# Expert indices spread over partitions through DRAM instead of by TensorE, with another order of maxima, value products and score tiles

### What does this kernel compute?

```python
h = _layernorm(x) * (1 + cb) + sb
q = (h @ w_q).reshape(b, n, HEADS, DIM_HEAD).transpose(0, 2, 1, 3)
k = (h @ w_k).reshape(b, n, HEADS, DIM_HEAD).transpose(0, 2, 1, 3)
gates = sigmoid((h @ w_gate).reshape(b, n, HEADS, EXPERTS).transpose(0, 2, 1, 3))
sel = argmax(gates, axis=-1)
gm = one_hot(sel, EXPERTS) * gates
values = einsum('bhne,ehdk,bnd->bhnk', gm, value_experts, h)
sim = where(causal_mask, lowest, einsum('bhid,bhjd->bhij', q * SCALE, k))
out = einsum('bhij,bhjk->bhik', softmax(sim), values)
out = einsum('bhne,ehkd,bhnk->bhnd', gm, output_experts, out)
x = x + gb * out.sum(axis=1)
```

### What does the change do?

The transposes of `sel`, the copy on ScalarE and the spreading products go. Instead, eight DMAs per batch store `sel`, number by number, into a DRAM tensor with one row per head, and eight more (two for each pair of heads) read a row back into 64 partitions each. They go into slots of the split queries and keys that have served by then, and VectorE reads the index there, in SBUF, rather than in PSUM. The row of maxima of each head is sent by the same queue, behind the stores.

In the same change, the order of work is altered. Head 0 takes its key tiles in the order that begins with tile 4, whose score goes to another PSUM bank; the wait for the last picks of the value stage stands now behind its first score tile. Maxima, value products and scores of the heads come in another order on TensorE, and VectorE puts the first half of the outputs of the head before between the maxima of the next. The mask of chosen experts of the next batch is made behind the output sum and not ahead of it. ScalarE makes its split of the queries earlier.

```diff
 MAX_ORDER = [4, 0, 5, 1, 6, 2, 7, 3]
-KEY_ORDER = [0, 4, 1, 5, 2, 6, 3, 7]
+KEY_ORDER = [[4, 0, 5, 1, 6, 2, 7, 3]] + [[0, 4, 1, 5, 2, 6, 3, 7]] * (H - 1)
...
 HEAD_ORDER = (
-    ("values", (0, 1, 2)), ("max", (0,)), ("score", (0,)), ("max", (1, 2)), ("score", (1,)), ("max", (3,)),
-    ("score", (2,)), ("max", (4,)), ("score", (3,)), ("max", (5,)), ("score", (4,)), ("max", (6,)), ("score", (5,)),
-    ("max", (7,)), ("values", (3, 4, 5)), ("score", (6, 7)), ("row", ()), ("values", (6, 7)),
+    ("max", (0, 1)), ("values", (0, 1, 2, 3, 4)), ("max", (2, 3)), ("score", (0,)), ("values", (5,)), ("score", (1,)),
+    ("max", (4,)), ("score", (2,)), ("max", (5,)), ("score", (3,)), ("max", (6, 7)), ("score", (4, 5)),
+    ("values", (6, 7)), ("row", ()), ("score", (6, 7)),
 )
-SECOND_ORDER = (("values", (0, 1, 2, 3, 4, 5)),) + tuple(
-    step for step in HEAD_ORDER if step[0] != "values") + (("values", (6, 7)),)
+SECOND_ORDER = (
+    ("max", (0, 1)), ("values", (0, 1, 2, 3, 4, 5)), ("max", (2, 3)), ("score", (0, 1)), ("max", (4,)), ("score", (2,)),
+    ("max", (5,)), ("score", (3,)), ("max", (6, 7)), ("score", (4, 5)), ("values", (6, 7)), ("row", ()), ("score", (6, 7)),
+)
 LAST_ORDER = (
...
 FIRST_ORDER = (
-    ("score", (0,)), ("max", (0, 1)), ("score", (1,)), ("max", (2,)), ("score", (2,)), ("max", (3,)), ("score", (3,)),
-    ("max", (4, 5)), ("score", (4,)), ("max", (6, 7)), ("score", (5, 6, 7)), ("row", ()),
+    ("score", (0, 1)), ("max", (0, 1)), ("score", (2,)), ("max", (2,)), ("score", (3,)), ("max", (3, 4)), ("score", (4,)),
+    ("max", (5,)), ("score", (5,)), ("max", (6, 7)), ("score", (6, 7)), ("row", ()),
 )
...
         gb_ready = sem("gb_ready", 1)
-        selT_ps = sem("selT_ps", 1)
-        selT_ready = sem("selT_ready", 1)
+        sel_ready = sem("sel_ready", 1)
+        sel_stored = sem("sel_stored", 16 * H)
         oT_ps = sem("oT_ps", HP)
         oT_ready = sem("oT_ready", HP)
-        selB_ps = sem("selB_ps", HP)
+        selB_in = [sem(f"selB_in_{p}", 32) for p in range(HP)]
         z_ready = sem("z_ready", HP * E)
...
-        row_of_b = sb("row_of_b", [H, HP * 128], bf16)
...
-        selT_all, h2_hi = in_one_place("selT_all", [128, 2 * N], bf16, "h2_hi", [C, N], f32r)
-        h2T, h2_lo, selT = spare[:, 0:N], p_rounded[:, 0, N:2 * N], selT_all[0:H, 0:N]
+        h2_hi = sb("h2_hi", [C, N], f32r)
+        h2T, h2_lo = spare[:, 0:N], p_rounded[:, 0, N:2 * N]
         v_sb = sb("v_sb", [128, T, H, K + 1])
...
         v_lower = nc.dram_tensor("v_lower", [C, E, H * K], f32).ap()
+        sel_rows = nc.dram_tensor("sel_rows", [H, N], f32).ap()
         qk = sb("qk", [128, 2, HP, N])
...
             return bank(0 if h else 4)[0:T, 0:128]
+        def chosen(p):
+            return q_hl[:, 2, :] if p == 0 else k_hh[:, (p + 1) % 3, :]
...
+            def spread_experts(p):
+                for i in range(2):
+                    row = sel_rows[2 * p + i:2 * p + i + 1, :].broadcast_to([K, N])
+                    sp.dma_start(chosen(p)[i * K:(i + 1) * K, :].bitcast(f32), row).then_inc(selB_in[p], 16)
             def batch(b, load_next, again):
+                sp.wait_ge(sel_ready, upto(sel_ready, 1))
+                for h in range(H):
+                    sp.dma_start(sel_rows[h, :].rearrange("(t p) -> p t", p=128),
+                                 sel[:].rearrange("p (t h) -> p t h", h=H)[:, :, h],
+                                 allow_slow_non_contiguous=True).then_inc(sel_stored, 16)
                 for h in range(H):
...
                                  mrow[:, h % 2, :].bitcast(f32)).then_inc(maxrow_in, 16)
+                sp.wait_ge(sel_stored, upto(sel_stored, 16 * H))
+                sp.wait_ge(score_ps, upto(score_ps, T * (H - 2)))
+                spread_experts(0)
+                spread_experts(1)
+                sp.wait_ge(score_ps, upto(score_ps, T * (H - 1)))
+                spread_experts(2)
+                sp.wait_ge(score_ps, upto(score_ps, T * H))
+                spread_experts(3)
                 if again:
...
-                for n, j in enumerate(KEY_ORDER):
+                for n, j in enumerate(KEY_ORDER[h]):
                     pool.wait_ge(prob_ready, upto(prob_ready, T * h + n + 1))
...
                         upper_queries(n // 46)
-                    if n in (40, 42, 44):
+                    if n in (36, 38, 40):
                         act.wait_ge(proj_ready, upto(proj_ready, 4))
-                        upper_parts(2, n // 2 - 20)
+                        upper_parts(2, n // 2 - 18)
                 act.wait_ge(proj_ready, upto(proj_ready, 2 * HP))
...
                         act.wait_ge(av_ps, upto(av_ps, 2 * (h - 1)))
-                    for n, j in enumerate(KEY_ORDER):
+                    for n, j in enumerate(KEY_ORDER[h]):
+                        if n == 0 and 2 <= h + 1 < H:
+                            upper_queries(h + 1)
                         if n == 0 and 3 <= h + 2 < H:
...
                             upper_parts(h + 2, 2)
-                        if n == 5 and 2 <= h + 1 < H:
-                            upper_queries(h + 1)
-                        if h == H - 1 and n == 1:
-                            act.wait_ge(selT_ps, upto(selT_ps, 1))
-                            nc.scalar.activation(selT[:], bank(0, 2)[0:H], ACT.Copy).then_inc(selT_ready, 1)
...
                 v.tensor_reduce(top[:], lg[:], AX.X, ALU.max).then_inc(top_ready, 1)
+            def experts_ranked():
                 dve.wait_ge(top_ready, upto(top_ready, 1))
...
                 link(v.tensor_tensor(eq[:], eq[:], const("rank").unsqueeze(1).broadcast_to([128, T * H, E]), ALU.mult))
+            def experts_masked():
                 link(v.tensor_reduce(best[:], eq[:], AX.X, ALU.max))
-                v.tensor_scalar(sel[:], best[:], -1.0, float(E), ALU.mult, ALU.add)
+                v.tensor_scalar(sel[:], best[:], -1.0, float(E), ALU.mult, ALU.add).then_inc(sel_ready, 1)
                 link(v.tensor_tensor(mask[:], eq[:], best[:].unsqueeze(2).broadcast_to([128, T * H, E]), ALU.is_equal))
...
                         lower_queries(0)
-                    if n in (30, 50):
-                        lower_queries(1 + n // 50)
+                    if n in (33, 43):
+                        lower_queries(1 + n // 43)
                 v.memset(v_sb[:, :, :, K:K + 1], 1.0).then_inc(mask_ready, 1)
...
                 for h in range(1, H):
                     if h + 1 < H:
-                        maxima(h + 1, range(T))
-                    if h + 2 < H:
-                        lower_queries(h + 2)
-                    if h + 1 < H:
-                        max_row(h + 1)
+                        maxima(h + 1, (0, 1, 2))
                     if h == H - 1:
                         v.tensor_copy(gb_sb[:], modb[:, MOD_GB:MOD_GB + 1]).then_inc(gb_ready, 1)
...
                     heads_out(h - 1, 0)
+                    if h + 1 < H:
+                        maxima(h + 1, (3, 4, 5))
+                    if h + 2 < H:
+                        lower_queries(h + 2)
+                    if h + 1 < H:
+                        maxima(h + 1, (6, 7))
+                        max_row(h + 1)
                     heads_out(h - 1, 1)
...
                         dve.wait_ge(oT_ready, upto(oT_ready, p + 1))
-                        dve.wait_ge(selB_ps, upto(selB_ps, p + 1))
+                        dve.wait_ge(selB_in[p], upto(selB_in[p], 32))
                     if n >= Z_SLOTS:
                         dve.wait_ge(z_used, upto(z_used, n - Z_SLOTS + 1))
-                    v.scalar_tensor_tensor(z[:, n % Z_SLOTS, :], bank(4, 2), float(e), oT[:, p % 2, :],
+                    v.scalar_tensor_tensor(z[:, n % Z_SLOTS, :], chosen(p).bitcast(f32), float(e), oT[:, p % 2, :],
                                            ALU.is_equal, ALU.mult).then_inc(z_ready, 1)
...
                     experts_chosen()
+                    experts_ranked()
                     upto.ahead = 0
...
                     upto.ahead = 1
+                    experts_masked()
                     gate_values()
...
             rotated_back(0, 2)
-            v.tensor_copy(row_of_b[:].rearrange("h (p i k) -> h p i k", i=2, k=K),
-                          const("row_of", H).rearrange("h (p i k) -> h p i k", i=2, k=128)[:, :, :, 0:K])
             attended()
...
             experts_chosen()
+            experts_ranked()
+            experts_masked()
             gate_values()
...
-                    j = KEY_ORDER[n]
+                    j = KEY_ORDER[h][n]
                     if n >= 2:
...
                     dst, off = score_slot(j)
+                    if (h, n) == (0, 1):
+                        pe.wait_ge(val_first, upto(val_first, T))
+                        pe.wait_ge(val_picked, upto(val_picked, T * (E - 1)))
                     if n == 0:
...
-                    need = 1 + max(KEY_ORDER.index(j) for j in range(i + 1))
```

(15 more changed lines are left out.)

### What does the profiler show before the change?

The page is one execution under the profiler, slowest core; times in us unless marked ns, Lnnn a source line. Parts: engine busy times, 40 slices in busy tenths (PEclk is TensorE's granted clock), DMA queues, the critical chain, the costliest instruction groups (busy, mean ns, idle before and its releaser), DMA issues.

```text
span 1011.6 us, 19398 instructions
## 1 busy us (share of the span) xinstructions
PE 957.8 (95%) x8128; PEld 689.2 (68%) x8128; DVE 715.5 (71%) x1467; ACT 403.6 (40%) x518; POOL 220.2 (22%) x350
## 2 busy tenths in 40 slices
PE   6499899999999889999999989999999989999997
PEld 4487678874558668885547767887555867888543
DVE  4778777756777977756686887776667797775654
ACT  3363267432043257743014417753202523774100
POOL 2601443210001243430000134331001023432000
PEclk9699999999999999999999999999999999999999
DMA  9300000000300000000030000000020000000000
GB/s 253 118 1 1 1 2 2 3 2 1 104 21 1 0 2 3 2 2 1 0 105 22 1 1 2 3 3 2 1 84 4 18 0 1 2 2 3 2 1 21
DMA packets 15386, 20.17 MB, mean 20 GB/s; under 512 B 1346, under 2 KB 14019, under 8 KB 14659
## 3 DMA queue, kind: packets, MB, share of 16 engines
q1 hardware_dynamic: 15154, 18.54, 6.1%
q10 hardware_dynamic: 144, 0.39, 0.1%
HBM read 14.60 MB, written 4.19 MB: 19 GB/s over the span
## 4 chain that ended last, share of the span: by engine, by line
PE 84%; DVE 8%; ACT 4%; issue 2%; POOL 1%; DMA 0%; SPq 0%; DVEq 0%; ACTq 0%; POOLq 0%
PE PS L1177 22%; PE PS L1085 14%; PE PS L1066 14%; PE PS L1038 6%; PE PS L1104 5%; PE PS L1106 5%; PE PS L1105 5%; PE PS L1013 4%; PE PS L917 3%; ACT p_sb L569 3%; DVE v_sb L772 2%; DVE PS L747 2%; POOL v_lo L377 1%; PE PS L931 1%; PE PS L934 1%
## 5 line engine op out<-in xcount | busy, mean ns | idle before, releaser
L747 DVE CUSTOM_DVE_ANT_0 PS<-PS,causal_row 128x640 f32<-128x640 f32 (+7 forms) x256 | 191.7, 777 | 64.7 <-PE PS L1038 62.3
L1177 PE MATMUL PS<-qk,o_w 128*128 128x512 f32 x512 | 228.4, 595 | 0.1
L569 ACT ACTIVATE p_sb<-PS 128x1024 f32<-128x1024 f32 (+7 forms) x256 | 155.1, 646 | 165.5 <-PE PS L1066 162.8
L772 DVE COPY_PREDICATED v_sb<-p_sb,PS 128x512 f32<-128x512 uint32 x224 | 153.2, 740 | 36.5 <-PE PS L1106 32.5
L830 DVE SCALAR_TENSOR_TENSOR qk<-PS,qk 128x1024 f32<-128x1024 f32 x128 | 149.5, 1217 | 35.5 <-PE PS L1151 23.6
L1177 PEld LDWEIGHTS PS<-qk,o_w 128*128 128x128 f32 x512 | 94.1, 190 | 106.6 <-issue 100.5
L1085 PE MATMUL PS<-v_sb,p_sb 128*64 128x65 f32 x4608 | 151.8, 224 | 0.5
L1085 PEld LDWEIGHTS PS<-v_sb,p_sb 128*64 128x64 f32 x4608 | 140.9, 138 | 16.3 <-issue 14.7
L1066 PE MATMUL PS<-q_hl,k_hh 128*128 128x512 f32 (+3 forms) x384 | 122.3, 373 | 5.9 <-DVE v_sb L772 3.6
L397 POOL TENSOR_SCALAR_AFFINE_SELECT p_sb<-p_sb 128x128 f32<-128x128 f32 x256 | 74.8, 301 | 227.6 <-ACT p_sb L569 224.0
L1104 PE MATMUL PS<-v_hi,h_hi 128*128 128x512 f32 x256 | 104.9, 410 | 14.0 <-DVE v_sb L772 11.0
(11 more groups left out here) (142 smaller groups left out, 954.3 us busy)
## 6 DMA issues: line engine op xcount, KB each, us to landing
v_lo<-v_lower SPq DMA_DIRECT2D x3, 2048.0 KB, 7.8
x_sb<-x SPq DMA_DIRECT2D x4, 512.0 KB, 4.8
qk<-v_exp SPq DMA_DIRECT2D x1, 2048.0 KB, 11.4
o_w<-o_exp SPq DMA_DIRECT2D x4, 512.0 KB, 12.8
v_lower<-v_lo SPq DMA_DIRECT2D x1, 2048.0 KB, 6.2
out<-v_sb SPq DMA_DIRECT2D x4, 512.0 KB, 3.0
qk<-consts SPq DMA_DIRECT2D x1, 640.0 KB, 9.6
q_hm<-mrow SPq DMA_DIRECT2D x32, 4.0 KB
```

The costliest lines, as they stand in the source:

```text
L569: nc.scalar.activation(p_sb[:, h % 2, P_AT[j]:P_AT[j + 1]], src, ACT.Exp, scale=SCALE).then_inc(prob_ready, 1)
L747: v.tensor_tensor_reduce(keys_of, keys_of, causal_row[:, N - 128 * (t + 1):N], 1.0, -3e38, ALU.add, ALU.max, m8[:, h % 2, t:t + 1]).then_i ...
L772: v.copy_predicated(v_sb[:, t, :, 0:K], pick, tiles(value_slot(n), K)).then_inc(val_picked, 1)
L1177: last = mm(bank(i), o_w[:, n, :], z[:, n % Z_SLOTS, i * 512:(i + 1) * 512], start=n == 0, stop=n == HP * E - 1)
```

### What were the times without the change?

| what | value |
|---|---|
| median of three runs | 1013.17 us (1011.06 to 1013.69) |
| the profiled execution, its own time | 1013.32 us |
| its span in the profile | 1011.6 us |
| TensorE (PE) busy | 957.8 us, 95% |
| VectorE (DVE) busy | 715.5 us, 71% |
| ScalarE (ACT) busy | 403.6 us, 40% |
| GpSimd (POOL) busy | 220.2 us, 22% |
| chain of waits: PE, DVE, ACT | 84%, 8%, 4% |

### What happened to the run time?

Change in run time: -2.7%.

The changed kernel took 984.26 us (median of five runs, 982.54 to 985.29) against 1011.51 us (1010.33 to 1013.69) for the kernel before, run beside it: a ratio of 0.9725, 95% interval 0.9707 to 0.9743, or 27 us less where some 18 had been forecast. The profiled execution took 982.71 us.

A forecast was written before the change was run, and what follows sets the result against it. It took TensorE to set the pace, busy for 957.8 of 1011.6 us. Its terms, 12.4 + 3.0 + 2.5 = 17.9 us less, led to a forecast of 995.5 us, between 984 and 1008.

The forecast's parts named there:

- the sum: Whole kernel: 12.4 us for the spreading plus 3.0 and 2.5 us for two waits, 17.9 us less.
- the new order moves two waits: TensorE's waits at the second value product, 3.0 us, and at the first score tile, 2.5 us counted of 3.6.
- The two waits that were named: The second value product's wait for the mask, 3.0 us, and the first score tile's for the last pick, 2.5 us.
- the output sum ahead of the mask: At the second value product: it no longer waits for the output sum, 3.0 us in all.
- The spreading: On TensorE, eight transposes and four pairs of spreading products leave each batch: about 3.1 us, over four batches 12.4 us.
- the 3.1 that were counted: TensorE, per batch: 1.0 us for the transposes plus 4 x 0.53 us for pairs of spreading products.
- the stores stay hidden: DMA stores before the first score: 8192 single numbers per batch take 33 us, with 48 us available.
- VectorE's mask costs the same from SBUF as from PSUM: VectorE's multiplication by the mask goes on with the same elements, behind no listed wait of TensorE; no term.
- the order within the heads: Stage of heads: counted at nothing, as the row transposes wait only 3.8 us and other gaps are small.

### Why was the prediction right in direction and too small?

**The main cause was missing from the sum.** The larger part of the 27 us comes from the new order, not from the DMAs, and the largest single piece of it is that two subtractions of VectorE and GpSimd no longer meet. In the kernel before, GpSimd's subtraction for the keys began 0.1 us ahead of VectorE's for the queries, and VectorE's took 3.36 us for 1.22; TensorE then stood 2.3 us in each batch. With VectorE's subtractions alone moved the kernel before took 1001.80 us in place of 1011.17, and with GpSimd's alone moved 1001.31 us. With the old places put back in the changed kernel, the collision was back and cost 6.6 us. The Trainium skill, in "SBUF — State Buffer", section "Who interferes with whom", says that a VectorE instruction with two SBUF inputs contends with a GpSimd instruction that reads SBUF, and that the order of issue decides which of the two blocks the other; the 3.36 us beside 1.22 agree, and so does the run in which only GpSimd's instruction was moved. The changed kernel shows the other direction, which costs it nothing: there VectorE's subtractions start 0.05 to 0.16 us ahead of other GpSimd instructions in 24 cases and keep their 1.22 us, GpSimd's take about 1 us longer, its busy time rises from 220.2 to 243.2 us, and no wait of TensorE is for GpSimd.

**The failed step** was the sentence that the new order moves two waits, worth 5.5 us together: the moved subtractions stood in no term of the sum, so their 9.4 to 9.9 us, measured alone, were put at nothing without a reason. The list of TensorE's waits had an 11.0 us entry of the value products on VectorE's picks, longest 2.3 us, larger than any that I priced, and I took only the smaller ones for which I could name a line in the diff. The line was there: the places of two subtractions changed from 30 and 50 to 33 and 43. It looked like tidying.

**The two waits that were named** were sized well, by the starts in the two traces; no run took them alone. With the output sum ahead of the mask, the second value product started 0.70 us after the first instead of 1.86 us, in three batches: 3.5 us for the 3.0 forecast. The first score lost its wait of 1.07 us behind the last value product, and the second score tile took over 0.52 us of it, 2.2 us net in four batches for the 2.5 forecast.

**The spreading**, forecast at 12.4 us, gave 9.0 us alone in the old order (1002.22 us against 1011.17) and some 11 us in the new one (the order alone took 0.9837 of the kernel before, both together 0.9725). By the stages without a low clock it was 3.0 us a batch in the new order, close to the 3.1 that were counted, but made up otherwise. In the output stage the count was too low, 0.73 us a pair measured for the 0.53 that I had taken from the starts of neighbouring instructions. In the stage of heads it was too high, 0.86 us for 1.5: the prediction had all of it in stretches where TensorE never rests, but without the transposes the first score of head 7 stands 0.47 us in each batch, by its time for its row of maxima. In the old order, 2.8 us went back to another wait: the row of maxima of head 6 came late, and the first score, up to 1.2 us later, stood for it. In the changed kernel that score comes 3.4 us after the row is sent, not 2.6, and doesn't wait.

**That the stores stay hidden** was right. The estimate was 33 us by 65 ns a packet; the packets ran for 27 us, and 17 us were left before the first row of maxima was ready. That VectorE's mask costs the same from SBUF as from PSUM was right as well, 1220 ns against 1217.

**The sum**, with what was measured: 9 to 11 us for the spreading, 3.5 and 2.2 us for the named waits, and 9.4 to 9.9 us for the collision alone (6.6 when put back), makes 21 to 27 us. The pieces overlap through TensorE's clock. Before, the granted clock fell to 0.5 (1.2 of 2.4 GHz) for 3.4 us in three value stages, right behind the stand of 2.3 us; of the value stages with the collision, in all runs, 6 of 12 had such a fall, of the 20 without it none. After, it fell in three batches at the start of head 1's values, behind waits of 0.85 and 0.68 us. So one kind of fall went with the collision and another came, and the two cancel, about 1.5 us each time. The value stages' 21.4 us are thereby accounted for: 9.1 for TensorE's four stands, 4.6 for the three falls, 3.5 for the output sum and 4.3 for the first score's wait.

What stays open is the worth of the new order within the heads. The run that put the old one back left ScalarE's part changed, and by the 11.3 us that the scores then waited for ScalarE its 11 us are mostly that mismatch. By the traces of two batches without a low clock, the stage of heads was 0.1 to 0.3 us shorter when only the order was changed, with a wait of 0.5 us in it that had lain ahead of the stage before. That makes some 0.7 us a batch for the order within the heads, which the prediction had put at nothing; no run isolates it.

### What carries over to other kernels?

Before pricing what a change says that it does, take every entry of TensorE's waits that is larger than the terms of your sum and ask which line of the diff touches it, small changes of a place in the order included. An instruction whose longest time stands far above its median at the same shape, as 3359 ns above 1220 here, is worth a look at what runs on the neighbouring engine in that microsecond. A wait that a change removes has to be looked for again behind it, as a late transfer or a lower clock.

### What did the runs show of the hardware that was not expected?

VectorE's subtraction of 64x1024 numbers, both inputs in SBUF, took 1.22 us alone and 3.36 to 3.37 us when GpSimd's subtraction (2.4 us) had started just before it: 2.1 us more, of the 2.3 us that GpSimd's still had to run. The other way round, GpSimd's product with the gate, 1.04 us alone, took 2.08 us when VectorE's subtraction had started 0.05 us before it (the changed kernel, third batch):

```profile
555.55 1.22 DVE L785 TENSOR_TENSOR q_hl<-qk,q_hl 64x1024 fp32r<-64x1024 f32 x1
...
555.60 2.08 POOL L438 TENSOR_TENSOR v_sb<-v_sb,gate 128x512 f32<-128x512 f32 x1 [1.70 <-DVE v_sb L797]
```

The granted clock at the start of head 1's values (windows of the changed kernel; after the times the busy time of each engine, the clock stands behind POOL's):

```profile
588.00:590.00 2.00, 0.68 (x4) 0.48 (x4) 0.86 (x3) 1.95 (x3) 1.32 (x2) 1.00 0.00 0
...
591.00:592.00 1.00, 1.00 (x24) 1.00 (x22) 0.29 (x3) 0.63 (x1) 0.33 (x1) 0.50 0.00 0
```

TensorE had worked 0.68 us in the 2 us before it fell. The same 84 products, in the third batch at the lower level for most of their time and in the first at full:

```profile
590.22 4.14 PE L1118 MATMUL PS<-v_sb,p_sb 128*64 128x65 f32 x84
```

```profile
120.45 2.67 PE L1118 MATMUL PS<-v_sb,p_sb 128*64 128x65 f32 x84
```

The first batch had waited 0.84 and 0.68 us at the same two places and kept its clock. What decides between the two isn't seen here.

A row of 4 KB that TensorE waits for came late in four batches of four with the spreading by DMA in the old order: by the times of the packets, one of its packets started when a 16 KB load of instructions ended, up to 1.1 us behind the others, and TensorE stood 0.4 to 1.0 us. That the load was the cause is read from the times alone.
